# Two GpSimd additions per unit become accumulating SBUF transfers in a graph-attention layer

### What is the reference?

```python
h = jnp.maximum(_layernorm(x, axis=-1), 0.0)
allowed = (adj > 0) | (jnp.swapaxes(adj, 1, 2) > 0) | eye
q, k, v = heads(split(h @ Wqkv.T + bqkv))
scores = jnp.einsum('bhqd,bhkd->bhqk', q * scale, k)
scores = jnp.where(allowed[:, None], scores, -jnp.inf)
attn = jax.nn.softmax(scores, axis=-1)
ctx = jnp.einsum('bhqk,bhkd->bhqd', attn, v)
h = _layernorm(h + ctx @ Wo.T + bo, ln1_g, ln1_b)
ff = jax.nn.relu(h @ W1.T + b1) @ W2.T + b2
out = x + _layernorm(h + ff, ln2_g, ln2_b)
```

### What does the change do?

The two additions of a quad (one per half of the heads) become one transfer of the whole buffer, 128 partitions of 2048 f32 numbers (1024 KB), that adds its source to what stands in the destination. GpSimd issues it after the second of the pairs is complete. Both consumers wait for its 16 counts instead of the two of the additions. The places in the programs stay as they are: `quad5` follows `pair(11)`, `quad6` follows `pair(13)`, on GpSimd.

```diff
                 if r is None:
                     pe.wait_ge(pairs_made, 2 * (n * PAIRS + m) + 2)
                 else:
-                    pe.wait_ge(quads_made[quad_engine[r]], quads_until(r, n))
+                    pe.wait_ge(quads_made[quad_engine[r]], 16 * quads_until(r, n) // 2)
...
                     if before // 2 in quad_engine and before % 2 == 0:
-                        gp.wait_ge(quads_made[quad_engine[before // 2]], quads_until(before // 2, n))
+                        gp.wait_ge(quads_made[quad_engine[before // 2]], 16 * quads_until(before // 2, n) // 2)
...
             def quad(n, r):
-                for half in range(2):
-                    heads = slice(2 * half, 2 * half + 2)
-                    gp.wait_ge(pairs_made, 2 * (n * PAIRS + 2 * r + 1) + half + 1)
-                    gp.tensor_tensor(pairs[:, 1, heads], pairs[:, 0, heads], pairs[:, 1, heads], ALU.add) \
-                        .then_inc(quads_made["pool"], 1)
+                gp.wait_ge(pairs_made, 2 * (n * PAIRS + 2 * r + 2))
+                gp.dma_start(pairs[:, 1], pairs[:, 0], accum_op=ALU.add).then_inc(quads_made["pool"], 16)
```

### Where does the old version spend its time?

The page is one execution under the profiler, slowest core; times in us unless marked ns, Lnnn a source line. Parts: engine busy times, 40 slices in busy tenths (PEclk is TensorE's granted clock), DMA queues, the critical chain, the costliest instruction groups (busy, mean ns, idle before and its releaser), DMA issues.

```text
span 4188.6 us, 60703 instructions
## 1 busy us (share of the span) xinstructions
PE 4007.5 (96%) x23172; PEld 1647.4 (39%) x23172; DVE 3172.0 (76%) x3572; ACT 2958.5 (71%) x3650; POOL 3432.2 (82%) x1737
## 2 busy tenths in 40 slices
PE   5789999999999999999999999999999999999996
PEld 2324443444443344443344444344444444333333
DVE  1578778877778777778777878777877877877773
ACT  3677777777777777777777777777777777666662
POOL 2578888888888888888888888888888888888784
PEclk7899999999999999999999999999999999999998
DMA  6733455433544435344453335543355443523300
GB/s 192 221 108 97 124 152 161 121 114 105 160 145 124 125 120 162 109 128 126 141 164 108 111 116 157 161 126 111 96 161 146 131 121 107 160 88 95 91 21 16
DMA packets 441926, 525.93 MB, mean 126 GB/s; under 512 B 22304, under 2 KB 352032, under 8 KB 441632
## 3 DMA queue, kind: packets, MB, share of 16 engines
q1 hardware_dynamic: 441632, 522.02, 42.4%
HBM read 404.50 MB, written 117.44 MB: 125 GB/s over the span
## 4 chain that ended last, share of the span: by engine, by line
PE 80%; DVE 8%; ACT 4%; issue 4%; POOL 3%; DMA 1%; SPq 0%; DVEq 0%; POOLq 0%; ACTq 0%
PE slot L729 20%; PE ctx_ps L760 19%; PE bank L791 11%; PE den_ps L743 9%; PE bank L800 9%; DVE probs L1131 5%; PE bank L696 4%; PE bank L774 3%; PE bank L676 2%; ACT slot L1037 2%; PE bank L704 2%; POOL pairs L1429 1%; DVE ctxT L1155 1%; POOL pairs L1436 1%; DMA adj_rows<-in_adj 1%
## 5 line engine op out<-in xcount | busy, mean ns | idle before, releaser
L1131 DVE TENSOR_TENSOR probs<-slot,mask 128x1024 f32<-128x1024 f32 x2048 | 2467.9, 1219 | 746.7 <-ACT slot L1037 675.3
L1429 POOL TENSOR_TENSOR pairs<-probs 128x1024 f32<-128x1024 f32 x1024 | 2399.1, 2364 | 539.6 <-DVE probs L1131 422.8
L1037 ACT ACTIVATE slot<-slot 128x1024 f32<-128x1024 f32 x2048 | 2060.4, 1011 | 1071.3 <-PE slot L729 1067.5
L729 PE MATMUL slot<-q_stack,k_stack 128*128 128x512 f16 x4096 | 1220.9, 383 | 69.1 <-DVE probs L1131 59.1
L760 PE MATMUL ctx_ps<-probs,v_sb 128*32 128x512 f32 x8192 | 1081.8, 600 | 0.0
L729 PEld LDWEIGHTS slot<-q_stack,k_stack 128*128 128x128 f16 x4096 | 305.3, 98 | 1184.1 <-DVE probs L1131 690.7
L791 PE MATMUL bank<-yT,w_sb 128*128 128x512 f32 x1024 | 518.7, 601 | 1.0 <-ACT yT L982 1.0
L800 PE MATMUL bank<-w_sb,mlp 128*128 128x256 f32 x2048 | 517.8, 384 | 0.0
L743 PE MATMUL den_ps<-pairs,ones 128*32 128x512 f32 x3584 | 471.6, 604 | 3.9 <-POOL pairs L1429 3.9
L800 PEld LDWEIGHTS bank<-w_sb,mlp 128*128 128x128 f32 x2048 | 382.3, 190 | 154.5 <-issue 53.3
L760 PEld LDWEIGHTS ctx_ps<-probs,v_sb 128*32 128x32 f32 x8192 | 204.4, 109 | 519.1 <-issue 487.7
(11 more groups left out here) (95 smaller groups left out, 2381.2 us busy)
## 6 DMA issues: line engine op xcount, KB each, us to landing
adj_cols<-in_adj SPq DMA_DIRECT2D x256, 512.0 KB, 3.9
adj_rows<-in_adj SPq DMA_DIRECT2D x256, 512.0 KB, 4.5
qk_dram<-mlp SPq DMA_DIRECT2D x64, 512.0 KB, 4.3
q_stack<-qk_dram SPq DMA_DIRECT2D x256, 128.0 KB, 5.4
k_stack<-qk_dram SPq DMA_DIRECT2D x56, 512.0 KB, 7.5
y<-h_dram SPq DMA_DIRECT2D x32, 512.0 KB, 4.5
yT<-in_x SPq DMA_DIRECT2D x32, 512.0 KB, 5.5
out<-z SPq DMA_DIRECT2D x32, 512.0 KB, 4.9
```

What stands on the lines that cost most here:

```text
L729: mm = pe.matmul(slots[half][:, e, :], k_stack[:, h, kt * P:(kt + 1) * P], q_stack[:, h, :], start=True, stop=True)
L1037: act.activation(slots[half][:], slots[half][:], ACT.Exp, scale=EXP_SCALE) \
L1131: dve.tensor_tensor(probs[:, s % PR, 2 * half:2 * half + 2, :], slots[half][:], mask[:, at:at + 1, :].to_broadcast([P, 2, T]), ALU.mult).t ...
L1429: gp.tensor_tensor(pairs[:, m % 2, heads], probs[:, a, heads], probs[:, a + 1, heads], ALU.add) \
```

### What were the times without the change?

| | |
|---|---|
| median of 3 | 4189.04 us |
| profiled execution | 4190.34 us, span 4188.6 us |
| PE busy | 4007.5 us (96%) |
| VectorE busy | 3172.0 us (76%) |
| ScalarE busy | 2958.5 us (71%) |
| GpSimd busy | 3432.2 us (82%) |
| L1429, `pairs<-probs` on GpSimd | x1024, 2399.1 us, mean 2364 ns |
| share of the 16 DMA engines' span | hardware_dynamic 42.4%; no queue of GpSimd in use |
| granted TensorE clock, mean | 0.987 |

### Did it help?

New time over old: 1.029, so slower.

The kernel after the change takes 4312.87 us (median of 4, 4309.82 to 4314.15) against 4190.01 us (4187.29 to 4191.7) before it: a ratio of 1.029, 95% interval 1.0274 to 1.0306, so 122.9 us slower. The profiled execution has a span of 4311.1 us.

A forecast was written before the change was run, and what follows sets the result against it. PE was taken to set the time; a landing of 10.8 us less 7.3 of slack and 1 hidden loses 2.5 us at each of 64 quads, 160 us in all, giving 4350 us, range 4190 to 4580.

The forecast's parts named there:

- PE sets the time and GpSimd's own work is off the path: PE is busy for 96% of the span; taking 299.9 us of quad additions off GpSimd gives almost nothing by itself.
- The slack: At quad 5, pair 12 may start 7.3 us after pair 11's end: 4.8 in use plus 2.5 free before step 28.
- One more microsecond hidden by PE's queued work: At each quad PE's queue hides 1 us more, estimated from its longest wait of 1.4; no loss up to 8.3 us.
- The time of the transfer: The 1024 KB quad transfer within SBUF lands in 9 to 13 us, likeliest 10.8; plain HBM loads took 6.9 to 10.3.
- The sum: Loss per quad 10.8 - 7.3 - 1 = 2.5 us; over 64 quads 160 us, 3.8%.
- The way to the other side: Transfer lands in under 7 us, pair 12 starts no later, kernel takes 4185 us; chance of within 0.2% was 0.15.

### Why was the prediction right?

Main cause: the sum of four steps (a quad) is ready about 4 us later by transfer than with additions, and GpSimd, which runs its program in order, waits for it before the next pair; VectorE may not write over the buffers which that pair reads, and PE, busy for 96% of the span before, waits for VectorE. The shown numbers: the change took 4312.87 us, 122.9 us more than the kernel before. With the transfers left in but a third buffer, so that the pair need not wait (its room came from leaving out the second dense layer's weights and their one load), the kernel took 4177.25 us; with no transfer but GpSimd additions that made the pair nearly as late, it took 4308.0 us.

The direction and its mechanism were read rightly from the profile. That the size, 160 us forecast, came out near is partly luck: two terms were off and in opposite directions, and parts of the loss were not in the sum.

Point by point:

- **PE sets the time and GpSimd's own work is off the path.** Right. GpSimd's busy time fell by 240 us and the kernel became 122.9 us slower; with the third buffer, where the additions were gone as well as the wait, the kernel won 11.5 us.
- **The slack.** Pair 11 is the last one in the first quad (quad 5), pair 12 the next, and VectorE's step 28 writes over what pair 12 reads. The prediction read 7.3 us from pair 11's end to pair 12's start as free: 4.8 in use and 2.5 between pair 12's end and step 28. The trace after gives 7.2: step 28 is late by the landing less 6.75 us, and another 0.45 us lie between pair 11's end and the issue and between landing and the next start. This step held almost to the tenth, except that the sum set the landing itself against the 7.3 us, without these 0.45.
- **One more microsecond hidden by PE's queued work, so that nothing is lost at a landing of 8.3 us or less.** Failed at quad 5: step 28 was late by 1.4 us already with a landing of 8.12 us, VectorE was late by every tenth above the slack, and the steps behind it did not make it up. At quad 6 in ordinary units about 1.5 us were lost and 0.8 made up by step 4 of the next unit, so there something of it is true.
- **The time of the transfer.** Put at 9 to 13 us, likeliest 10.8, after plain loads of 1024 KB from HBM (6.9 to 10.3 us). Too long, and outside the stated span: it landed in 8.1 us at the median, 8.6 in the mean at quad 5, 10.6 at most; the pair's start came 8.6 us after the pair before (mean 9.1 at quad 5). That it accumulates does cost: with the same transfer as a plain copy, which leaves the addition out, it landed in 5.3 us and the kernel took 4201.49 us. The Trainium skill, page DMA: Bandwidth & Descriptors, section "Anatomy of one DMA — SWDGE (gpsimd) path", fits a transfer that GpSimd issues as 2.0 us plus the bytes over 436 GB/s, which for 1,048,576 bytes is an estimate of 4.4 us. The plain copy's 5.3 us lies not far above that, beside other loads; the accumulating one's 8.1 us is nearly twice it, so for an accumulating transfer the measurement decides and not the fit.
- **The sum.** 2.5 us a quad and 160 us were forecast; measured were 122.9 / 64 = 1.9 us. The landing, 10.8 in the sum, was put 2.2 us too long at quad 5 (mean 8.6) and 2.7 at quad 6 (mean 8.1), and the microsecond of hiding, taken off wrongly, made up for part of that. With the mean landings as measured and the rest as it stood, the sum would have given 32 x (8.6 - 8.3) = 10 us at quad 5 and nothing at quad 6. The sum also treated the two quads alike, and they were not: quad 5 cost 1.9 us in the mean, quad 6 only 0.7 us in the median unit. Of the 122.5 us between the two spans 61.3 stand at quad 5, by the mechanism of the prediction. Of the next 24.5 us, 22.6 stand in 8 of 32 units, where a small GpSimd operation of 0.54 us, marking the mask's diagonal, stood in the queue behind the wait for quad 6's transfer, and VectorE waited up to 5.1 us for it in place of 2.1; moved ahead of the wait, it brought the kernel to 4281.6 us. Most of the rest, 29.8 us, stands behind quad 6. A lower granted clock of PE behind the longer stalls, told in the last section, has a share in these parts, at most about 25 us in all (an estimate from the clock's rows); it was not measured apart.
- **The way to the other side, no loss with a landing under 7 us.** It did not come about. The runs bear out its condition in the main: landings of 5.3 us left nothing at quad 5. But pair 12 started 5.8 us after pair 11 even so, in place of 4.8, and the kernel took 4201.49 us, 0.3% above the one before and not 4185.

### What carries over to other kernels?

Work taken off an engine that is not the bottleneck is worth little (here 11.5 us at best, for 300 us of additions); what decides is when its result is there, and who stands in line for it. Read the slack in the timeline before the change, from the end of the replaced work to the start of the instruction that needs it, and hold it against the landing of the transfer, not its issue (0.9 us here against 8.1). If a transfer's landing is longer than the slack (6.75 us here), give the next step another buffer, and put whatever doesn't need the transfer ahead of the wait in an in-order queue.

### What was not expected?

**PE's clock fell after the longer stalls.** Between 240 and 4100 us of the span the granted clock before the change was never at half; after it, 11 stretches stand at 0.5 (1.2 of 2.4 GHz), 51 us in all, so at most about 25 us of the loss (an estimate: half of the 51 us, after the matmuls below that took 1.01 and 1.06 us there in place of 0.59 and 0.60). Here is one of them, behind the late marking of the diagonal. The windows of the execution after (the window and its length, busy us and count of PE, its weight loads, VectorE, ScalarE and GpSimd, then the granted clock, the share of DMA and GB/s):

```profile
1020.00:1028.00 8.00, 8.00 (x44) 4.51 (x44) 5.68 (x7) 4.36 (x5) 2.86 (x2) 1.00 0.61 115
1028.00:1035.00 7.00, 4.33 (x29) 2.27 (x27) 1.66 (x3) 1.92 (x2) 4.46 (x4) 0.97 0.40 96
1035.00:1042.00 7.00, 5.72 (x28) 2.78 (x32) 5.60 (x9) 3.03 (x4) 3.15 (x3) 0.54 0.55 150
1042.00:1049.00 7.00, 7.00 (x43) 2.45 (x36) 2.68 (x6) 4.97 (x8) 6.92 (x7) 1.00 0.00 0
```

Its timeline around that stall, and then the same instructions before the change:

```profile
1032.85 0.53 POOL L1377 TENSOR_SCALAR_AFFINE_SELECT adj_rows<-adj_rows 128x128 int32<-128x128 int32 x2
...
1033.47 1.22 DVE L1113 SCALAR_TENSOR_TENSOR mask<-adj_rows,bank 128x1024 uint8<-128x1024 int32 x1 [5.13 <-POOL adj_rows L1377]
...
1036.28 1.01 PE L729 MATMUL slot<-q_stack,k_stack 128*128 128x512 f16 x2 [3.95 <-DVE probs L1131]
1037.09 1.06 PE L689 MATMUL bank<-ident,xh 128*128 128x128 f32 x4
```
```profile
1004.85 0.59 PE L729 MATMUL slot<-q_stack,k_stack 128*128 128x512 f16 x2 [0.91 <-DVE probs L1131]
1005.28 0.60 PE L689 MATMUL bank<-ident,xh 128*128 128x128 f32 x4
```

PE stood idle for 3.95 us, and the matmuls behind it took 1.01 and 1.06 us in place of 0.59 and 0.60. The kernel with added GpSimd additions and no transfers had such stretches as well (11, 58 us in all; mean clock 0.981, as after the change, against 0.987 before), the one with a third buffer had none, so they come from the stalls and not from the transfers.

**The same transfer does not always take the same time.** Quad 5's landed between 7.0 and 10.6 us after the issue, quad 6's between 6.9 and 9.0. The three lowest, 6.9 to 7.0 us, are in the last two units with no other packet beside them; in an ordinary unit, 8.1 to 8.2 us, other transfers kept the 16 engines busy for 7 to 11% of the time between issue and landing, and in unit 3, 9.9 us, for 48%. In unit 30, 10.6 us, the first packet came 3.6 us after the issue in place of 1.5. VectorE's delay followed: 0.25 us with the landing of 7.0 us, 4.6 with that of 10.6.

**A GpSimd addition with both inputs the same took less:** 1.89 us against 2.36 us with two different inputs, same size. No run tells why.
